# New order of the setup and the first iteration on all engines, in a fused AdaLN/FFN kernel

## What was changed

The work is the same; four queues take it in another order, up to the end of iteration 0. Small helpers that only wrap statements of before (`blo`, `alo`, `tsum`, `tlo`, `csb`, `cb`, `t1` to `t4`, `llo`, `ah`, `th`, `lh`, `lora`, `w11`, `w12`, `w21`, `w22`, `agg_out`, `agb_out`, `cond`, ...) are left out.

```diff
 # SP: new helpers
+            def rx0():
+                sp.wait_ge(v_x1, 2)
+                for b in range(4):
+                    sp.dma_start(raw(0, 0)[:, b, :], x1[16 * b:16 * b + 16, 0, :, :]).then_inc(d_rx[0], 16)
+            def load_agg1(b):
+                sp.wait_ge(p_v, 1)
 ...
+            def x0():
+                sp.wait_ge(v_ag, 2)
+                sp.wait_ge(a_ag, 6)
+                load_x(0)
 # SP: order behind the loads of Wcr
-            load_x(0)
-            load_x(1)
-            load_xT(1, 0)
-            load_xT(1, 1)
-            sp.dma_start(Wsr[:, 3], Wsd[1]).then_inc(d_w12, 16)
-            sp.dma_start(Wsr[:, 6], Wsd[3]).then_inc(d_w22, 16)
-            sp.dma_start(Wsr[:, 0], Wsd[0]).then_inc(d_w11, 16)
-            sp.dma_start(Wsr[:, 2], Wsd[2]).then_inc(d_w21, 16)
-            sp.dma_start(Lr[:, :], Ld).then_inc(d_l, 16)
-            load_agg(1)
-            rx(0, 0)
-            load_agb(1)
-            sp.wait_ge(d_gw, 16)
-            sp.wait_ge(d_gg, 128)
-            load_x(2)
-            load_x(3)
-            rx(0, 1)
+            w22()
+            x0()
+            load_xT(1, 0)
+            load_xT(1, 1)
+            load_x(1)
+            w12()
+            load_agg1(0)
+            load_agg1(1)
+            agg_out()
+            load_agg1(2)
+            rx0()
+            load_agg1(3)
+            load_agb(1)
+            rx(0, 1)
+            load_x2(2)
 ...
 # ACT: new helper, and the order behind the evacuations
+            def rx0():
+                act.wait_ge(v_x1, 2)
+                for b in range(4):
+                    act.dma_start(raw(0, 0)[:, 4 + b, :], x1[64 + 16 * b:80 + 16 * b, 0, :, :]).then_inc(d_rx[0], 16)
-            (the 4 issues of agg) Ah; bias(0, 0..3); wc(0); ut(0); (agbD); tuu(0); wc(1); vhi(0)
-            (the issue of aggD); Th; txh(1, 0); txh(1, 1); bias(1, 0); bias(1, 1); Ls; ut(1); tuu(1)
-            xs(0, 0); w(0); pc(0, 0); pc(0, 1); xs(0, 1); hA(0); vhi(1); w(1); w(2); cpGH(0); pc(0, 2)
+            gg(0..3); wc(0); ah(); w11(); ut(0); bias(0, 0); tuu(0); bias(0, 1); txh(1, 0); vhi(0)
+            txh(1, 1); bias(0, 2); agb_out(); wc(1); bias(0, 3); rx0(); th(); ut(1); bias(1, 0); tuu(1)
+            bias(1, 1); lora(); w(0); xsr0(); w21(); xsd(0, 0); pc(0, 0); pc(0, 1); lh(); xsr(0, 1)
+            vhi(1); xsd(0, 1); w(1); hA(0); pc(0, 2); w(2); pc(0, 3)
 ...
 # DVE: new helpers (xs(0, q) in two parts), and the order
+            def xlr(q):
+                dve.wait_ge(a_xr, q + 1)
+                dve.tensor_tensor(XL(0, q)[:, 2], raw(0, q)[:, :, 1:128:2], XH(0, q)[:, 2].bitcast(fp32), ALU.subtract).then_inc(v_xr, 1)
+            def xld(q):
+                dve.wait_ge(a_xs, q + 1)
+                dve.tensor_tensor(XL(0, q)[:, 0:2], XD(0, q)[:, 0:2], XH(0, q)[:, 0:2].bitcast(fp32), ALU.subtract).then_inc(v_xs, 1)
-            evac(1); Bl; evac(3); txl(0, 0); txl(0, 1); agbs; agb; Tr sum; csB; Al; wc(0); vv(0); vlo(0)
-            wc(1); addx(0, 0); addx(0, 1); cbX x4; addx(0, 2); addx(0, 3); Tl; txl(1, 0); txl(1, 1)
-            t3; t1; xd(0, 0); t2; xs(0, 0); vv(1); xd(0, 1); Ls low; ty(0, 0); ty(0, 1); w(0); lA(0)
-            vlo(1); xs(0, 1); t4; addx(1, 0); addx(1, 1); w(1); ty(0, 2); w(2); ty(0, 3); S1(0); S3(0)
-            S2(0); S4(0); lC(0); w(3); txl(2, 0); addx(1, 2); addx(1, 3); xd(1, 0); xs(1, 0); zc(0)
+            evac(1); blo(); evac(3); txl(0, 0); agb_small(); agb_first(); cb(0); txl(0, 1); csb(); cb(1)
+            tsum(); cb(2); alo(); wc(0); vv(0); cb(3); vlo(0); txl(1, 0); txl(1, 1); addx(0, 0); addx(0, 1)
+            t3(); addx(0, 2); addx(0, 3); t1(); tlo(); wc(1); xd(0, 0); xlr(0); t2(); xld(0); vv(1)
+            xd(0, 1); ty(0, 0); llo(); xlr(1); vlo(1); ty(0, 1); t4(); lA(0); w(0); xld(1); addx(1, 0)
+            addx(1, 1); ty(0, 2); w(1); ty(0, 3); w(2); S1(0); addx(1, 2); S3(0); txl(2, 0); S2(0); xd(1, 0)
+            S4(0); addx(1, 3); lC(0); xs(1, 0); w(3); txl(2, 1); addU(0); zc0()
 ...
 # PE: unit_p(0, g) waits for the first part alone, unit_c(0, g) for the second
                 if g % 2 == 0:
-                    pe.wait_ge(v_xs, 2 * s + g // 2 + 1)
+                    if s == 0:
+                        pe.wait_ge(v_xr, g // 2 + 1)
+                    else:
+                        pe.wait_ge(v_xs, 2 * s + g // 2 + 1)
 ...
+                if s == 0 and g % 2 == 0:
+                    pe.wait_ge(v_xs, g // 2 + 1)
 # PE: order (bsum: the 8 products with Bh first, then the 8 with Bl)
-            agb products; bsum; u(0, 0); u(0, 1); tu(0); v(0); cond; o(0, 0..3); u(1, 0); u(1, 1); tu(1); v(1)
-            p(0, 0); p(0, 1); c(0, 0); c(0, 1); rows 0, 1; o(1, 0); rows 2, 3; o(1, 1); rows 4, 5; p(0, 2)
-            rows 6..8; c(0, 2); p(0, 3); rows 9..11; c(0, 3); ...
+            bsum(); agb products; cond(); u(0, 0); u(0, 1); tu(0); v(0); o(0, 0..2); u(1, 0); o(0, 3); u(1, 1)
+            tu(1); p(0, 0); v(1); p(0, 1); c(0, 0); c(0, 1); o(1, 0); o(1, 1); p(0, 2); rows 0, 1; p(0, 3)
+            row 2; c(0, 2); c(0, 3); row 3; o(1, 2); ...
```

More of the change, by code:

```diff
@@ L296, in load_agg @@
                 sp.wait_ge(p_v, s)
[L297 to L302, removed]
                 for h in range(2):
@@ L305, in load_agg, with w12, w22, agg_out @@
                     sp.dma_start(agg[64 * h:64 * h + 64, :, 64 * h:64 * h + 64], src).then_inc(d_gg, 16)
+            def rx0():
[4 more added lines that the diff above has]
+                sp.wait_ge(p_v, 1)
+                h, t = b % 2, b // 2
+                sp.dma_start(agg[64 * h:64 * h + 64, t, 64 * h:64 * h + 64],
+                             stage[4 + b:5 + b, :].rearrange("p (i o) -> p i o", i=C)).then_inc(d_gg, 16)
+            def w12():
+                sp.dma_start(Wsr[:, 3], Wsd[1]).then_inc(d_w12, 16)
+            def w22():
+                sp.dma_start(Wsr[:, 6], Wsd[3]).then_inc(d_w22, 16)
+            def x0():
+                sp.wait_ge(v_ag, 2)
+                sp.wait_ge(a_ag, 6)
+                load_x(0)
+            def agg_out():
+                sp.wait_ge(v_ag, 2)
+                sp.wait_ge(a_ag, 6)
+                sp.dma_start(aggD.rearrange("n i o -> n (i o)"), stage[:, :]).then_inc(d_gw, 16)
+            def load_x2(t):
+                sp.wait_ge(d_gw, 16)
+                sp.wait_ge(d_gg, 128)
+                load_x(t)
             def rx(s, q):
@@ L364, in _ @@
             load_xT(3, 0)
+            load_x2(4)
+            rx(2, 0)
             load_agg(3)
             load_agb(3)
-            rx(2, 0)
             load_xT(3, 1)
@@ L472, in xs, with xsr, xsd @@
                 copy(XH(s, q)[:, 0:2], XD(s, q)[:, 0:2]).then_inc(a_xs, 1)
-            def xsr(s):
+            def xsr(s, q=1):
                 if s >= NS:
                     return
[L477 to L481, removed]
+                act.wait_ge(d_rx[q], 128 * (s + 1))
+                if s > 0:
+                    act.wait_ge(p_c, 4 * s + 2)
+                copy(XH(s, q)[:, 2], raw(s, q)[:, :, 1:128:2]).then_inc(a_xr, 1)
+            def xsd(s, q=1):
                 if s >= NS:
                     return
-                act.wait_ge(v_d, 2 * s + 2)
-                copy(XH(s, 1)[:, 0:2], XD(s, 1)[:, 0:2]).then_inc(a_xs, 1)
+                act.wait_ge(v_d, 2 * s + q + 1)
+                copy(XH(s, q)[:, 0:2], XD(s, q)[:, 0:2]).then_inc(a_xs, 1)
             def pc(s, g):
@@ L594, in w, with gg, ah, w11 @@
                 copy(Wsh[:, j], Wsr[:, j]).then_inc(a_w, 1)
+            def rx0():
+                act.wait_ge(v_x1, 2)
+                for b in range(4):
+                    act.dma_start(raw(0, 0)[:, 4 + b, :], x1[64 + 16 * b:80 + 16 * b, 0, :, :]).then_inc(d_rx[0], 16)
+            def gg(b):
+                act.wait_ge(v_ag, 2)
+                act.wait_ge(a_ag, 6)
+                act.wait_ge(g_con, 5)
+                h, t = b % 2, b // 2
+                act.dma_start(agg[64 * h:64 * h + 64, t, 64 * h:64 * h + 64],
+                              stage[b:b + 1, :].rearrange("p (i o) -> p i o", i=C)).then_inc(d_gg, 16)
+            def ah():
+                act.wait_ge(d_a, 16)
+                copy(Ah[:, :, :], Ar[:, :, :]).then_inc(a_a, 1)
+            def w11():
+                act.dma_start(Wsr[:, 0], Wsd[0]).then_inc(d_w11, 16)
+            def w21():
+                act.dma_start(Wsr[:, 2], Wsd[2]).then_inc(d_w21, 16)
+            def lora():
+                act.dma_start(Lr[:, :], Ld).then_inc(d_l, 16)
+            def agb_out():
+                act.wait_ge(v_agb, 1)
+                act.dma_start(agbD, agbs).then_inc(d_abw, 16)
+            def th():
+                act.wait_ge(v_t, 1)
+                copy(Th[:, :, :, :], Tr[:, :, :, :]).then_inc(a_t, 1)
+            def xsr0():
+                act.wait_ge(p_cb, 1)
+                act.wait_ge(d_abw, 16)
+                xsr(0, 0)
+            def lh():
+                act.wait_ge(d_l, 16)
+                copy(Ls[:, :], Lr[:, :]).then_inc(a_l, 1)
```

(339 more changed lines are left out.)

65 lines of the change are left out of this document (8 added, 57 removed).

## What the kernel has to compute

```
x = x + L0_ffn(L0_cond(x)); x = x + L1_ffn(L1_cond(x))      # x: 128 x 64 x 1024, float32
L0_cond: h = gelu(gelu(cond W0 + b0) W1 + b1); att = softmax(h W2 + b2)
         out = einsum('bk,koi->boi', att, weight) @ x + att @ bias_k      # one 64 x 64 matrix per b
L0_ffn:  out = x @ (A @ B.T).T + bias                        # 1024 -> rank 128 -> 1024
L1_cond: out = grouped conv1d(x, 9 taps, 4 groups) + cond @ c_weight.T + fside
L1_ffn:  base = x @ W_up.T (1024 x 1024)
         out = base + expert[argmax(x @ gate_w.T + expert_bias)]: lora_B (lora_A x), rank 8
```

## The kernel as it stood

| | us |
|---|---|
| median of 3 runs | 1138.39 (1136.06 to 1138.64) |
| profiled execution, its own time | 1136.9 |
| its span | 1135.2 |
| PE busy | 1092.1 (96%) |
| DVE busy | 912.9 (80%) |
| ACT busy | 613.4 (54%) |

### Profiler output for the unedited kernel

The page is one execution under the profiler, slowest core; times in us unless marked ns, Lnnn a source line. Parts: engine busy times, 40 slices in busy tenths (PEclk is TensorE's granted clock), DMA queues, the critical chain, the costliest instruction groups (busy, mean ns, idle before and its releaser), DMA issues.

```text
span 1135.2 us, 19123 instructions
## 1 busy us (share of the span) xinstructions
PE 1092.1 (96%) x7020; PEld 1059.5 (93%) x7020; DVE 912.9 (80%) x1670; ACT 613.4 (54%) x1243; POOL 4.0 (0%) x17
## 2 busy tenths in 40 slices
PE   6577999999999999999999999999999999999998
PEld 4467999999999999999999999999999999999998
DVE  5887778888887888888788788888888888888774
ACT  6555545555554555555455555545555554555541
POOL 1000000000000000000000000000000000000000
PEclk9678999999999999999999999999999999999999
DMA  9823455445545444454644455554445555444421
GB/s 344 248 44 62 139 151 130 124 123 119 150 145 155 123 127 123 118 148 146 155 127 127 121 117 150 145 153 126 119 124 126 148 147 146 134 118 124 100 57 75
DMA packets 118048, 152.03 MB, mean 134 GB/s; under 512 B 21836, under 2 KB 91980, under 8 KB 117804
## 3 DMA queue, kind: packets, MB, share of 16 engines
q1 hardware_dynamic: 117348, 148.63, 48.7%
q10 hardware_dynamic: 608, 2.20, 0.5%
HBM read 80.87 MB, written 35.95 MB: 103 GB/s over the span
## 4 chain that ended last, share of the span: by engine, by line
PE 90%; DVE 5%; SPq 1%; DMA 1%; issue 1%; ACT 1%; DVEq 0%; ACTq 0%
PE M L1256 40%; PE G L1256 9%; PE H L1256 9%; PE F L1205 8%; PE F L1162 7%; PE F L1132 3%; PE F L1134 3%; PE F L1133 3%; PE M L1192 2%; PE F L1192 2%; PE M L1287 2%; SPq L318 1%; DMA xTr<-in_xT_dram 1%; PE F L1149 1%; PE F L1150 1%
## 5 line engine op out<-in xcount | busy, mean ns | idle before, releaser
L1256 PE MATMUL M<-Wsh,yh 128*128 128x384 f32 x896 | 314.3, 351 | 0.3 <-DVE x L927 0.3
L1256 PE MATMUL M<-Wsl,yh 128*128 128x384 f32 x896 | 304.0, 339 | 0.0
L1256 PE MATMUL M<-Wsh,yl 128*128 128x384 f32 x896 | 303.7, 339 | 0.0
L801 DVE STREAM_TRANSPOSE yr<-F 128x512 f32<-128x512 f32 x126 | 90.4, 717 | 139.1 <-PE F L1205 90.5
L1256 PEld LDWEIGHTS M<-Wsh,yh 128*128 128x128 f32 x896 | 169.4, 189 | 5.3 <-DVE x L927 1.0
L1256 PEld LDWEIGHTS M<-Wsl,yh 128*128 128x128 f32 x896 | 169.8, 190 | 2.8
L1256 PEld LDWEIGHTS M<-Wsh,yl 128*128 128x128 f32 x896 | 169.0, 189 | 0.0
L408 ACT ACTIVATE yh<-yr 128x1024 fp32r<-128x1024 f32 (+1 forms) x127 | 119.9, 945 | 54.8 <-DVE yr L816 44.3
L508 ACT ACTIVATE F<-F,cbX 128x128 f32<-128x128 f32 x248 | 69.0, 341 | 95.1 <-PE F L1192 95.1
L508 ACT ACTIVATE F<-M,cbX 128x128 f32<-128x128 f32 x260 | 72.4, 341 | 72.3 <-PE M L1192 72.3
L408 ACT ACTIVATE xTh<-xTr 128x1024 fp32r<-128x1024 f32 x64 | 67.2, 1053 | 61.4 <-DMA xTr<-in_xT_dram 61.4
(11 more groups left out here) (204 smaller groups left out, 2487.2 us busy)
## 6 DMA issues: line engine op xcount, KB each, us to landing
x<-in_xP_dram SPq DMA_DIRECT2D x64, 516.0 KB, 4.2
Xr<-x SPq DMA_DIRECT2D x512, 64.5 KB, 2.5
out_dram<-x SPq DMA_DIRECT2D x64, 516.0 KB, 3.4
xTr<-in_xT_dram SPq DMA_DIRECT2D x64, 512.0 KB, 3.9
agb<-agb_scratch SPq DMA_DIRECT2D x31, 128.0 KB, 3.5
Wsr<-in_Wsd_dram SPq DMA_DIRECT2D x4, 768.0 KB, 16.8
agg_scratch<-stage ACTq DMA_DIRECT2D x1, 2048.0 KB, 10.4
agg<-agg_scratch SPq DMA_DIRECT2D x60, 32.0 KB, 3.2
```

What stands on the lines that cost most here:

```text
L801: dve.transpose(dst.rearrange("p j k m -> p (j k) m").rearrange("p (k r) (g b n) -> p g b k r n", r=2, g=2, b=4)[:, g % 2], F[g % 2][:, :] ...
L1256: last = pe.matmul(dst, w[:, y, k, :], m, start=fresh and n_ == 0, stop=k == 3 and n_ == 2, skip_group_check=True)
```

## Measured

The kernel now needs 1.6% less time.

The changed kernel takes 1119.46 us (1119.11 to 1119.79, four runs), beside 1138.52 us for the one before: the ratio is 0.9838, with a 95% interval of 0.982 to 0.9855. The predicted time was 1127 us.

A forecast was written before the change was run, and what follows sets the result against it. PE was taken as the limit from 125 us on; ahead of that it waits for VectorE. Gains of 4.5 us at the first row and 7 us behind it make 11.5 us off 1138.4: 1127 us, range 1117 to 1136.

The forecast's parts named there:

- 4.5 us at the first row: Ahead of the first row: VectorE's reordered queue has the low part of y ready near 53.6 instead of 58.1 us.
- 7 us behind it: After the first row: earlier low parts of xT and next X close most remaining xT waits, more full clock; about 7 us.
- where the gain could lie: Ahead of 125 us only: PE is busy 1004.8 of 1010 us after that, so any gain stays to the end.
- The feared way out: First convolution's copies land behind the 2 MB write, W_up's late block delays t4: about 1143 us; slower by over 0.3%, 0.05.

## Looking back

### Why the prediction was right, and where it was wrong

The forecast was 1127 us, 11.5 us less than before; the kernel took 1119.46 us, 19.1 us less (17.6 us between the two profiled executions). The time fell inside the range (1117 to 1136 us) and the direction was right, but the sum of 11.5 us was made of one term that did not come (4.5 us at the first row) and one that was far too small (7 us behind it). That the errors partly made up for each other is luck.

**Right: where the gain could lie.** The prediction said that from 125 us on TensorE is the limit, and that whatever is won ahead of that stays. The first row of iteration 2 comes 16.8 us earlier, and the profiled span is 17.6 us shorter.

**Wrong: 4.5 us at the first row.** It was forecast by counting VectorE's queue in the new order, with its waits for the convolution's copies gone. The first row came 0.5 us later. xT of step 1 did come 5.8 us sooner, and the wait ahead of the first half of the copies went. But the count left out what other queues do to VectorE: ScalarE now issues half of the first copies, which took it 4.88 us, and makes the high part of the convolution's weights only after that, so VectorE waited for it for 1.48 us (read from the trace; no run took these issues away again); and the second half of the copies, though issued until 44.97 instead of 48.57 us, landed 6.0 us after the last issue instead of 2.7 us, so VectorE waited for 2.75 us, as long as before (2.50 us). With the two loads that the change issues beside these copies (1.15 MB, at 41 us) moved back to 21 us, that wait vanished and the first row came 1.9 us earlier. The two waits, 4.2 us together, are most of the 5.0 us between the forecast of the low part of y (ready at 53.6 us) and the result (58.6 us). The work in the queue was counted short as well: from the start of xT to the low part of y being ready the forecast has 21.6 us (32 to 53.6), and the trace has 28.5 us, of which only 4.6 us are waits; xT's start at 30.2 instead of 32 us took 1.8 us of that back.

**Too small: 7 us behind it.** The prediction saw that low parts of xT and of the next X come earlier, and that fewer holes let TensorE run at full clock. It named two waits of 4.7 us for xT there; the trace has one of 4.7 and one of 2.9 us, as the third of the 12.1 us of waits for xT, 4.45 us, stands ahead of the first row. Iteration 0 went from 61.1 to 44.0 us, 17.1 us: 8.2 us of idle time, from 11.3 to 3.1 us, and 8.9 us of clock, as half of the 17.7 us that it had worked at half clock. Three of the four stretches at half clock, 13.6 us that cost 6.8 us, set in during one of these waits or within a microsecond of its end (4.7 us for xT, 2.9 us for xT, 2.2 us for the logits), so the 9.8 us of waiting had another 6.8 us of clock with them. That the one brings the other was seen when a wait was moved: with xT of step 2 made earlier alone, the stretch from 76.0 to 82.8 us went from 0.51 to 1.00 of the clock, and the half clock came with the new wait instead, from 83 to 93 us. The fourth stretch, at the start of the iteration, stands behind a wait ahead of the first row and was not won: in the changed kernel that half clock falls on units moved ahead of the row, and over the whole execution the clock gave 6.2 us and the idle time 11.4 us. The prediction took 7 us for both together, where 12.1 us of idle time and 8.9 us of clock stood in the stretch that it had before it.

**The main cause: the new order of iteration 0 on all four queues.** With the old setup and only that order the kernel took 13.5 us less (1123.29 beside 1136.78 us), its iteration 0 44.2 us long; with the new setup and the old order of iteration 0 it took 1135.89 beside 1136.78 us, no difference that can be measured. The setup is worth something only in front of the new iteration, by difference about 4 us (profiled spans of 1121.4 us without and 1117.6 us with it); in front of the old one, what starts sooner is waited away at the next unit.

**Neither of the single moves tried carries it.** Moving xT of step 2 ahead in the kernel before removed TensorE's 4.7 us wait and gave nothing (ratio 1.0009): a wait of 5.7 us for the next X stood in its place. With both moved it was 4 us (1132.83 beside 1136.86 us). The other 9.5 us of the iteration's 13.5 lie in the rest of the order: VectorE's and ScalarE's other moves, and TensorE's units, which were not told apart; the two sides lean on each other, as TensorE's queue must not reach a unit before its operands' turn in the others. That part of the split is open, and so is which part of the setup gives its 4 us: v of step 1 made earlier alone gave nothing (1123.8 us, ratio 0.9885 beside 0.9884).

**The feared way out.** The prediction feared that half of the copies would land behind the 2 MB write and that the late block of W_up would hold up the difference made of it. VectorE did not wait for the first half of the copies, and that difference, t4, started at 55.77 us with no wait. The late block did harm, but to the copies in flight beside it. And single issues of the first copies took up to 2.43 us on ScalarE while the write was in flight (30.1 to 39.2 us), against 0.6 us for the later ones, so the write may have its part in the 4.88 us; no run moved it alone.

The Trainium skill describes the clock's part in "TensorE: Matmul & The Clock Gate", section "HAM oscillation — how this bites in real kernels": a loop in which TensorE waits for data again and again has its clock throttled by the waits, so each burst starts cold. The trace before shows this pattern, with half clock from its waits on, and the trace after, without those waits, has none from 59 us to the last microseconds.

### What to carry to other kernels

Price a wait of TensorE by what the granted clock does after it as well: here three waits of 9.8 us together had another 6.8 us of lost clock with them. Count the clock over the whole execution, as a stretch at half clock can move to other work instead of going. A wait in front of one operand hides the next one behind it, so a single move in a tight queue can remove the longest wait and give nothing; look at when the following operands are ready before counting its gain. When an order is counted, count also the time that another engine spends issuing DMAs ahead of what is needed, and which loads are in flight beside the transfer that is awaited.

### What the runs showed of the hardware

Issuing DMAs in a row held up the engine that issued them. The first eight copies from SBUF to SBUF took SyncE 9.45 us to issue in the kernel before (x8), and 4.77 and 4.88 us on two queues side by side in the changed kernel (x4 each); a later eight took 5.34 and 5.13 us on SyncE alone. SyncE before, then SyncE after:

```profile
32.15 9.45 SPq L318 DMA_DIRECT2D Xr<-x  x8
...
43.23 5.34 SPq L318 DMA_DIRECT2D Xr<-x  x8
```

```profile
33.75 4.77 SPq L305 DMA_DIRECT2D Xr<-x  x4
...
39.84 5.13 SPq L348 DMA_DIRECT2D Xr<-x  x8
```

A copy took 0.6 us to issue in the later eight, and up to 3.19 us in the first eight. What was different is the 2 MB write of the mixed matrices, in flight from 28.8 to 39.2 us before and from 30.1 to 39.2 us after; all issues of more than 1 us for these copies began in that time. Full DMA engines were not enough for it: in the changed kernel the later eight were issued at 0.6 us each from 40 to 45 us, although the DMA engines were 94% busy from 41 us on, with the two late loads among it. But the write was not the only place for a long issue, as two loads issued right behind a row of others, at 12.5 and 13.9 us in the kernel before, took 1.42 and 1.29 us. What makes an issue long was not tested. To split the issues halved their time but cost ScalarE 4.88 us in which it computed nothing. A single issue need not: a load that ScalarE issued at 20.33 us, for 0.82 us, lay beside an activation from 20.27 to 21.45 us, and the next one started at 21.36 us. The Trainium skill, "DMA: Bandwidth & Descriptors", section "Issuing engines are not separate DMA queues", says that DMAs of all engines run interleaved on the same 16 DMA engines, and that starting them from several saves only the issuing time, usually small beside the transfer. The traces agree with the first, as loads issued by ScalarE delayed SyncE's copies by 2 us or more; but here the issue was not small: 5.05 us for the later eight copies in the kernel with the two loads issued early, where their median time from issue to landing was 2.5 us.
